# Loading the weights through ScalarE's DMA queue in sixteen uneven transfers

### What is the reference?

```python
h = relu(layernorm(x))                    # x: (8192, 256) float32
adj_hat = adj + eye(8192)                 # adj: (8192, 8192) float32, nearly all zeros
d = 1 / sqrt(adj_hat.sum(axis=1))
out = x + (d[:, None] * adj_hat * d[None, :]) @ h @ W.T + b    # W: (256, 256)
```

### What was edited?

SP no longer issues the load of the weights. ScalarE issues it ahead of its first computation, as sixteen transfers: of 1, 2, 3, ... 15 partitions, and a last one of 8, which together are the 128 partitions. Each adds 16 to the semaphore `wt_in`, and TensorE waits for 256 in place of 16.

```diff
+RUNGS = list(range(1, 16)) + [8]
+RUNG_AT = [sum(RUNGS[:i]) for i in range(len(RUNGS))]
...
             load_x(0)
-            sp.dma_start(wt[:, :, :], w_t).then_inc(wt_in, 16)
             sp.dma_start(bias_row[0:1, :], bias).then_inc(bias_in, 16)
...
+            for first, count in zip(RUNG_AT, RUNGS):
+                act.dma_start(wt[first:first + count, :, :], w_t[first:first + count, :, :]).then_inc(wt_in, 16)
             act.wait_ge(bias_spread, 1)
             nc.scalar.copy(bias_all[:, :], bias_ps).then_inc(bias_ready, 1)
...
-                    pe.wait_ge(wt_in, 16)
+                    pe.wait_ge(wt_in, 16 * len(RUNGS))
```

### Where does the old version spend its time?

How to read it: one execution, slowest core, us unless ns; L and a number is a source line. 1 busy time by engine, 2 the same in 40 slices (tenths; PEclk the granted TensorE clock), 3 DMA queues, 4 the chain that set the end, 5 groups by cost and what they waited for, 6 DMA issues and landing times.

```text
span 824.8 us, 2994 instructions; the slowest of 8 cores (822.8 to 824.8 us)
## 1 busy us (share of the span) xinstructions
PE 353.9 (43%) x618; PEld 153.1 (19%) x618; DVE 338.0 (41%) x478; ACT 258.9 (31%) x300; POOL 320.4 (39%) x403
## 2 busy tenths in 40 slices
PE   0253253243323513315544253525344353888646
PEld 0121121111111101102211121212111111333435
DVE  2434334332442434335444444334533444545445
ACT  1323223322332322223333333323432333534432
POOL 5553653643624264666631443144224323220000
PEclk9966766756666758666567766676767577799988
DMA  9999999999999999999999999999999999999995
GB/s 271 341 345 338 340 346 334 345 343 342 342 344 346 341 339 346 342 344 344 348 344 341 343 342 344 343 340 347 339 345 345 344 342 346 346 344 347 341 344 188
DMA packets 23204, 278.33 MB, mean 337 GB/s; under 512 B 2577, under 2 KB 2962, under 8 KB 3730
## 3 DMA queue, kind: packets, MB, share of 16 engines
q1 hardware_dynamic: 23186, 278.15, 98.6%
HBM read 277.09 MB, written 1.05 MB: 337 GB/s over the span
## 4 chain that ended last, share of the span: by engine, by line
DMA 87%; DVE 9%; POOL 2%; issue 1%; SPq 0%; PE 0%; POOLq 0%; DVEq 0%
DMA chunk<-adj_rows 87%; DVE parts L420 8%; POOL lane_sums L320 1%; POOL lane_sums L319 1%; DVE x_own L473 0%; POOL h_own L304 0%; SPq L246 0%; DVE stats L408 0%; POOL root L344 0%; SPq L235 0%; POOL rstd L277 0%; PE banks L542 0%; POOLq L84 0%; DVE newton_row L427 0%; DVE meanvar L412 0%
## 5 line engine op out<-in xcount | busy, mean ns | idle before, releaser
L483 PE MATMUL banks<-t_tiles,dh 128*128 128x512 f32 x416 | 293.3, 871 | 439.4 <-ACT dh L387 439.4
L420 DVE TENSOR_REDUCE parts<-chunk 128x1 f32<-128x2048 f32 (+2 forms) x115 | 256.4, 2229 | 381.3 <-DMA chunk<-adj_rows 381.1
L355 ACT ACTIVATE chunk<-chunk 128x2048 f32<-128x2048 f32 (+2 forms) x115 | 214.3, 1864 | 395.5 <-DMA chunk<-adj_rows 395.2
L483 PEld LDWEIGHTS banks<-t_tiles,dh 128*128 128x128 f32 x416 | 114.2, 289 | 617.3 <-issue 617.3
L344 POOL TENSOR_TENSOR root<-total,minus_half 128x1 f32<-128x1 f32 x56 | 31.0, 554 | 265.9 <-DVE total L466 265.4
L299 POOL TENSOR_SCALAR var_eps<-meanvar 128x2 f32<-128x2 f32 x32 | 7.3, 228 | 197.0 <-DVE meanvar L412 196.8
L387 ACT ACTIVATE dh<-x_ring,scale 128x256 f32<-128x256 f32 x52 | 26.4, 508 | 150.4 <-DVE scale L442 150.4
L320 POOL TENSOR_TENSOR lane_sums<-lane_sums,t_tiles 128x1024 f32<-128x1024 f32 x28 | 65.5, 2341 | 2.2
L319 POOL TENSOR_TENSOR lane_sums<-lane_sums,t_tiles 128x1024 f32<-128x1024 f32 x28 | 65.6, 2343 | 1.0 <-DMA t_tiles<-adj_cols 0.2
L304 POOL TENSOR_SCALAR x_ring<-x_ring,meanvar 128x256 f32<-128x256 f32 x56 | 63.7, 1146 | 2.9
L427 DVE TENSOR_SCALAR newton_row<-root,total 128x1 f32<-128x1 f32 x56 | 15.3, 273 | 85.2 <-POOL root L344 85.2
(11 more groups left out here) (47 smaller groups left out, 109.1 us busy)
## 6 DMA issues: line engine op xcount, KB each, us to landing
chunk<-adj_rows SPq DMA_DIRECT2D x111, 2048.0 KB, 25.5
t_tiles<-adj_cols SPq DMA_DIRECT2D x28, 1024.0 KB, 31.0
x_ring<-x_rows SPq DMA_DIRECT2D x7, 1024.0 KB, 26.7
t_own<-adj_cols SPq DMA_DIRECT2D x4, 1024.0 KB, 33.2
x_own<-x_rows SPq DMA_DIRECT2D x1, 1024.0 KB, 34.0
chunk<-adj_rows SPq DMA_DIRECT2D x1, 1024.0 KB, 19.3
out_rows<-x_own SPq DMA_DIRECT2D x3, 256.0 KB, 2.6
chunk<-adj_rows SPq DMA_DIRECT2D x1, 512.0 KB, 20.1
```

What stands on the lines that cost most here:

```text
L355: nc.scalar.activation(rows, rows, ACT.Copy, accum_out=part_of(tile, 2 * i + 1)).then_inc(act_summed, 1)
L420: nc.vector.tensor_reduce(part_of(tile, 2 * i), chunk_of(n)[:, 0:half], AX, ALU.add).then_inc(dve_summed, 1)
L483: last = nc.tensor.matmul(m_ps[:, IH * f + k, :], features[:, P * f:P * f + P], t_of(tile)[:, BANK * k:BANK * k + BANK], start=start, stop ...
```

### What were the times without the change?

| what | value |
|---|---|
| time, median of 3 runs | 827.72 us (827.6 to 828.6) |
| profiled execution, span of the slowest core | 824.8 us (all cores: 822.8 to 824.8) |
| read from HBM by that core | 277.09 MB, mean 337 GB/s over the span |
| busy: PE, DVE, POOL, ACT | 43%, 41%, 39%, 31% |
| chain that ended last | DMA of the chunks 87%, VectorE's sums of them (L420) 8% |
| chunk transfers | 2048 KB each, 25.5 us from issue to landing |

### What was expected?

The prediction took the DMA transfer stream, at 338 to 347 GB/s, to bound the kernel. Its terms, +0.76 - 0.42 - 0.36 us, came to nothing measurable; it forecast 827.0 us, between 821.0 and 831.0.

### What happened to the run time?

New time over old: 0.9964, so close to no change.

The kernel with the change takes 824.85 us (median of 5 runs, 824.33 to 825.74) against 827.72 us before (5 runs, 826.88 to 828.60): a ratio of 0.9964, with a 95% interval from 0.9954 to 0.9975. That is 0.36% faster, inside the forecast range, but the likeliest case was forecast as no change.

A forecast was written before the change was run, and what follows sets the result against it.

The forecast's parts named there:

- the likeliest case: Whole kernel: a time within 0.2% of the kernel before, given a chance of 0.46.
- The bound: Whole kernel: transfers limit it, sixteen DMA engines at a share of 0.99 to 1.00 from 10 to 806 us.
- What was called hidden: ScalarE's start: sixteen issues of about 6.7 us fill it until about 8.7 us, before its first chunk at 15.52 us.
- The uneven split: Weights' load: if n partitions occupy n engines, the first engine carries 16 rows, the last hardly any, where each had 8.
- the sum: Whole kernel: +0.76 - 0.42 - 0.36 us, taken as nothing that can be measured.
- The early gain: Stream's start: engines set apart run at 344 instead of 338 GB/s over 20 us, worth 0.36 us.
- The charge for the lagging engine: Weights' load: the first engine is 16 KB behind the mean, at 21.5 GB/s a cost of 0.76 us.
- SP's 0.42 us: SP's queue: one issue fewer, counted as a saving of 0.42 us.
- The faster rival: Whole run: lasting offsets raise the rate from 344 to 347 GB/s, 7 us, so 820.5 us; faster by over 0.2%: 0.33.
- The slower rival: Whole run: lasting offsets disturb engines, 342 instead of 344 GB/s, 4.7 us, so 832.4 us; slower by over 0.2%: 0.21.

### Why the prediction missed its likeliest case, and what the runs showed

The main cause: the sixteen uneven transfers load the sixteen DMA engines with different numbers of bytes at the start of the run, and the stream of transfers that bounds the kernel then runs faster, on the chip of the result mostly early: at 347 instead of 342 GB/s from 20 to 120 us and at 344 instead of 343 up to 400 us, on the slowest core. Of the 2.9 us the traces show 2.1, the earlier landing of the last chunk (812.2 against 814.2 us, mean of the cores). With the same queue and the same number of issues but even loads the kernel took 830.71 us against 831.41 us before on that chip, a ratio of 0.9989 with an interval that reaches 1. With the uneven loads issued by SyncE (SP) instead it took 827.94 us there. With the uneven loads put off to 392 us and later it took 827.46 us, against 824.94 us with them at the start and 828.31 us before.

- **The bound was read rightly.** The prediction took the stream of transfers for the limit. The DMA share is 1.00 from 20 to 780 us in both traces, and every change of the time came with a change of the rate or of the stream's end.
- **What was called hidden was hidden.** ScalarE's sixteen issues took 8.31 us instead of the estimated 6.7. They were put behind the table load, but came ahead of it and pushed it from 0.72 to 9.06 us. All of it was over ahead of ScalarE's first chunk at 15.37 us; the weights were first read after 763 us.
- **The uneven split agrees with the packets.** The prediction supposed that a transfer of n partitions occupies n engines; the 112 additional small packets, 128 - 16, are what that gives. That the same engines serve all such transfers, so that the loads add up unequal, no run shows directly. With transfers of 8 partitions in place of even ones the first and the last increment of a chunk's semaphore lay 6.4 us apart from 20 to 120 us, against 3.8 us, as unequal loads would have it.
- **The step that failed is the sum**, which set 0.76 us of a lagging engine (16 rows of the weights where the mean is 8) against 0.42 us of SP's time and 0.36 us of a faster early stream, and called the rest too small to measure. The early gain was mis-sized. It was capped at the rate that the kernel before reaches later, 344 GB/s, and counted for 20 us only. The trace after shows 350 GB/s from 20 to 40 us and 347 over 100 us, above that cap: 100 us x 5/342 = 1.5 us, and 0.8 us more up to 400 us, 2.3 us in place of 0.36 us. By the packets (mean of the cores) 1.2 us were gained at 40 MB, near 120 us, 1.7 us at 135 MB, near 397 us, and 2.2 us at 270 MB (788.4 against 790.6 us). The sum came to nothing, which is 827.7 us; the forecast of 827.0 us stood 0.7 us below it without a term for that.
- **The charge for the lagging engine did not show.** With sixteen graded loads the span from 270 MB to the end was 33.5 us (821.9 - 788.4), as before (824.0 - 790.6 = 33.4). With the same bytes in sixteen transfers of 8 partitions, on one half of the engines if the same eight serve them all, it was 36.9 us, against 33.7 us with an even load on that chip, and this took back what the stream had gained: 830.95 us.
- **SP's 0.42 us can't be told from nothing.** Taking the weights off SP's queue, with even loads, brought 0.7 us of 831.4, with an interval from 1.8 us to nothing.
- **The faster rival had the rise and not its length.** It let the offsets hold 347 GB/s for the whole run, for 820.5 us. The rate was 347 GB/s until 120 us, and 344 behind that, as the kernel before reaches by itself from 400 us on; the time was 824.85 us. The slower rival, engines that disturb each other at 342 GB/s, did not occur.
- **Balance is at most a small part.** The uneven transfers could also have helped by taking bytes from engines that lag. Then they would help whenever they come; from 392 us on they brought 0.9 us, where at the start they brought 3.4 us on the same chip.

What stays open is why engines with unequal loads get more out of the memory early on. That equally loaded engines ask for their rows in step and collide is a guess, not something these runs show. The distance between the engines by itself is not the measure: the first and the last increment of a chunk's semaphore lay 1.8 us apart before the change from 20 to 120 us (mean of the cores), 2.7 us with it, and 3.8 us with the even sixteen transfers, which gained next to nothing. A spacing of the rows of 8192 instead of 8256 numbers left the kernel with its one load of the weights where it was (842.46 against 840.96 us, an interval of 0.9996 to 1.0027), and the uneven transfers gained 6.8 us there; but the old spacing with them wasn't run on that chip, so spacing and chip can't be told apart. Nor is the gain an early one everywhere. On the chip of the even load, half the step (1 KB from one engine to the next) had 345 against the even load's 342 GB/s from 20 to 120 us, 343 against 342 from there to 400 us and 344 against 343 from there to 780 us (means of the cores), and was 3.3 us faster. With the whole step issued by SP the lead over the even load was 0.2 us at 40 MB, 1.0 us at 135 MB and 2.0 us at 270 MB. No trace of the kernel before was taken on that chip, so it stays open whether its stream rises with time there as it does on the chip of the result, and why the lead grows to the end in one case and is made early in the other.

### What carries over to other kernels?

When a kernel is bound by a stream of large equal transfers and every DMA engine is always busy, compare the rate in GB/s by stretches all the same: there can be something to gain that is neither bytes nor issue time. Transfers of fewer than 16 partitions, in different numbers, can give the engines unequal loads where a small tensor has to be loaded anyway. The price here was 8.31 us of issues on an engine that waited for its first chunk. Load them early and in fine steps: the same transfers from 392 us on brought a quarter of the gain, and sixteen of 8 partitions lost at the end what they had gained. When such a gain is sized, the rate that the stream reaches later by itself is no cap: here it ran at 347 GB/s early, against 344 late. How long it lasts has to be read from a trace: on one chip most of it was made by 400 us, on another it grew to the end of the run.

### What did the runs show that was not expected?

- A DMA share of 1.00 does not mean that the rate is at its limit: at that share the same core received 342 GB/s and 347 GB/s from 20 to 120 us, where the weights were loaded first in sixteen uneven transfers, at most 32 KB to an engine by the count of partitions.
- Half the step, 1 KB from one engine to the next, gained no less than the whole: 0.9948 (0.9935 to 0.9962) on its chip, against 0.9955 (0.9942 to 0.9967) for the whole step issued by SP on the same chip, and 0.9964 and 0.9961 for the change itself on two others.
- Sixteen early transfers of 8 partitions each, which load one half of the engines alone if the same eight serve them all, still show at the end of the run: the increments of a chunk's semaphore lay 9.0 us apart from 400 to 780 us, against 6.2 us with an even load.
- Without the uneven transfers the stream came up by itself, on the slowest chip from 332 over 338 to 341 GB/s (20 to 120, to 400 and to 780 us, rows 8192 numbers apart, slowest core), as the increments of a chunk spread from 2.1 over 4.2 to 6.7 us (mean of the cores).
